# A two-layer token tower: the second factor is stored in 16 bits instead of the product, and the multiplication is done again in the next stage

### What does this kernel compute?

```python
def _L0_ffn_ref(x, w_gate, w_up, w_down):
    def act_qdq(x):                       # round to 16 bits by one scale for the whole tensor
        qmax = 2.0 ** (ACT_BITS - 1) - 1.0
        scale = jnp.maximum(jnp.max(jnp.abs(x)) / qmax, 1e-12)
        return jnp.clip(jnp.round(x / scale), -qmax - 1.0, qmax) * scale
    ...
    x = act_qdq(x)
    up = act_qdq(x @ lpbq_dequant(w_up).T)
    gate = act_qdq(x @ lpbq_dequant(w_gate).T)
    sig = fixed_qdq_u16(jax.nn.sigmoid(gate))
    gate = act_qdq(gate * sig)
    o = act_qdq(gate * up)
    return o @ lpbq_dequant(w_down).T

h = h + _L0_ffn_ref(_layernorm(h, axis=-1), ...)
h = h + _L1_attn_ref(_layernorm(h, axis=-1), ...)    # q, k, v and key scores come from this layernorm
```

### What was edited?

The product stage still multiplies, for the maximum, but keeps the product in one buffer and stores `ui`, the second factor, as int16. The down stage loads `gs` and `ui`; ScalarE rounds `gs` again and widens `ui` to 32 bits, GpSimd multiplies the two, and VectorE's rounding to `oi` reads that product. The loads run five batches ahead where they ran three ahead.

```diff
 # product stage
-        prod = tmp("prod", [P, 2, N])
+        prod = tmp("prod", [P, N])
 ...
-                    wait(sp, S["prod_ready"], at.count(1, 1))
-                    sp.dma_start(at.of(G.prod), prod[:, at.slot]).then_inc(S[f"prod_out{at.slot}"], 16)
+                    wait(sp, S["ui_ready"], at.count(3, 3))
+                    sp.dma_start(at.of(G.ui), ui[:, at.slot]).then_inc(S[f"ui_out{at.slot}"], 16)
 ...
                     wait(act, S["prod_ready"], at.count(1, -1))
+                    wait(act, S[f"ui_out{u}"], at.half(16))
                     act.wait_ge(S[f"gs_in{u}"], at.half(16, 16))
 ...
-                    wait(dve, S[f"prod_out{u}"], at.half(16))
-                    v.tensor_tensor(prod[:, u], gi[:, u], ui[:, u], ALU.mult).then_inc(S["prod_ready"], 1)
+                    v.tensor_tensor(prod[:], gi[:, u], ui[:, u], ALU.mult).then_inc(S["prod_ready"], 1)
 # down stage
-        prod = tmp("prod", [P, 2, N])
+        gs = tmp("gs", [P, 2, N], I32)
+        ui = tmp("ui", [P, 2, N], I16)
+        gi = tmp("gi", [P, 2, N], I32)
+        wide = tmp("wide", [P, 2, N], I32)
+        prod = tmp("prod", [P, 2, N], I32)
 ...
-                def load_prod(at):
+                def load_factors(at):
                     u = at.slot
-                    wait(sp, S["oi_ready"], at.count(1, -1))
-                    sp.dma_start(prod[:, u], at.of(G.prod)).then_inc(S[f"prod_in{u}"], 16)
+                    wait(sp, S["wide_ready"], at.count(1, -1))
+                    sp.dma_start(gs[:, u], at.of(G.gs)).then_inc(S[f"gs_in{u}"], 16)
+                    sp.dma_start(ui[:, u], at.of(G.ui)).then_inc(S[f"ui_in{u}"], 16)
 ...
+                def first_factor(at):
+                    u = at.slot
+                    act.wait_ge(S[f"gs_in{u}"], at.half(16, 16))
+                    wait(act, S["prod_ready"], at.count(1, -1))
+                    a.activation(gi[:, u], gs[:, u], ACT.Copy, scale=unscale[:, 2:3]).then_inc(S["gi_ready"], 1)
+
+                def second_factor(at):
+                    u = at.slot
+                    act.wait_ge(S[f"ui_in{u}"], at.half(16, 16))
+                    wait(act, S["prod_ready"], at.count(1, -1))
+                    a.copy(wide[:, u], ui[:, u]).then_inc(S["wide_ready"], 1)
 ...
                     if has_last:
                         q_copied(at.plus(-1))
-
+                    if at.j is not None or at.off + 4 < NB:
+                        first_factor(at.plus(4))
+                        second_factor(at.plus(4))
+
+                act.wait_ge(S["scale_ready"], 1)
+                for n in range(3):
+                    first_factor(At(n))
+                    second_factor(At(n))
                 high(At(0))
+                first_factor(At(3))
+                second_factor(At(3))
                 high(At(1))
 ...
+                def product(at):
+                    u = at.slot
+                    wait(pool, S["gi_ready"], at.count(1, 1))
+                    wait(pool, S["wide_ready"], at.count(1, 1))
+                    wait(pool, S["oi_ready"], at.count(1, -1))
+                    g.tensor_tensor(prod[:, u], gi[:, u], wide[:, u], ALU.mult).then_inc(S["prod_ready"], 1)
+
+                def body(at):
+                    root(at)
+                    if at.j is not None or at.off + 3 < NB:
+                        product(at.plus(3))
+
+                for n in range(3):
+                    product(At(n))
 ...
                 def quantised(at):
                     u = at.slot
-                    dve.wait_ge(S[f"prod_in{u}"], at.half(16, 16))
+                    wait(dve, S["prod_ready"], at.count(1, 1))
                     wait(dve, S["lo_ready"], at.count(1))
                     v.tensor_scalar(oi[:], prod[:, u], unscale[:, 0:1], None, ALU.mult).then_inc(S["oi_ready"], 1)
```

More of the change, by code:

```diff
@@ L1197, in prod_phase @@
         S = {n: sem("p_" + n) for n in ("gs_in0", "gs_in1", "scale_ready", "summed", "ui_ready",
-                                        "gi_ready", "prod_ready", "prod_out0", "prod_out1", "dve_step", "amax_ready",
+                                        "gi_ready", "prod_ready", "ui_out0", "ui_out1", "dve_step", "amax_ready",
                                         "amax_all")}
@@ L1216, in _ @@
                 for i in range(2):
-                    sp.wait_ge(S[f"prod_out{i}"], 16 * NB // 2)
+                    sp.wait_ge(S[f"ui_out{i}"], 16 * NB // 2)
             @block.tensor
@@ L1263, in body @@
                     wait(dve, S["ui_ready"], at.count(3, 3))
-                    wait(dve, S[f"prod_out{u}"], at.half(16))
-                    v.tensor_tensor(prod[:, u], gi[:, u], ui[:, u], ALU.mult).then_inc(S["prod_ready"], 1)
+                    v.tensor_tensor(prod[:], gi[:, u], ui[:, u], ALU.mult).then_inc(S["prod_ready"], 1)
                     wait(dve, S["prod_ready"], at.count(1, 1))
-                    steps.after(v.tensor_reduce(amax[:, 1:2], prod[:, u], AX.X, ALU.max, apply_absolute_value=True))
+                    steps.after(v.tensor_reduce(amax[:, 1:2], prod[:], AX.X, ALU.max, apply_absolute_value=True))
                     steps.after(v.tensor_tensor(amax[:, 0:1], amax[:, 0:1], amax[:, 1:2], ALU.max))
@@ L1301, in down_phase @@
         norm = Norm(tmp, 1)
-        unscale = tmp("unscale", [P, 2])
+        unscale = tmp("unscale", [P, 3])
         psD = own.enter_context(nc.psum_tensor("dps_down", [P, 2, KT, D], F32))
@@ L1308, in down_phase @@
         S = {n: sem("d_" + n) for n in (
-            "prod_in0", "prod_in1", "h1_in0", "h1_in1", "scale_ready", "oi_ready", "hi_ready", "lo_ready", "summed",
+            "gs_in0", "gs_in1", "ui_in0", "ui_in1", "gi_ready", "wide_ready", "prod_ready", "h1_in0", "h1_in1", "scale_ready", "oi_ready", "hi_ready", "lo_ready", "summed",
             "h2_ready", "x3_ready", "x3_turned", "xT_ready", "kv_summed", "q_summed", "part0_ready", "rest_ready",
@@ L1340, in body @@
                 def body(at):
-                    if at.j is not None or at.off + 3 < NB:
-                        load_prod(at.plus(3))
+                    if at.j is not None or at.off + 5 < NB:
+                        load_factors(at.plus(5))
                     if at.j is not None or at.off + 2 < NB:
@@ L1350, in _ @@
                 for n in range(2):
-                    load_prod(At(n))
+                    load_factors(At(n))
                     load_h1(At(n))
-                load_prod(At(2))
-                over_batches(sp, body, 3, 3)
+                for n in range(2, 5):
+                    load_factors(At(n))
+                over_batches(sp, body, 3, 5)
                 store_scores(At(NB - 2))
@@ L1477, in body @@
                         q_copied(at.plus(-1))
+                    if at.j is not None or at.off + 4 < NB:
[5 more added lines that the diff above has]
+                    second_factor(At(n))
                 high(At(0))
+                first_factor(At(3))
+                second_factor(At(3))
                 high(At(1))
-                over_batches(act, body, 3, 1)
+                over_batches(act, body, 3, 5)
                 body(At(NB))
@@ L1495, in root @@
                     g.tensor_tensor(norm.y[:], norm.var[:], power[:], ALU.pow).then_inc(S["root_ready"], 1)
-                over_batches(pool, root, 4, 2)
+                def product(at):
[10 more added lines that the diff above has]
+                    product(At(n))
+                over_batches(pool, body, 4, 4)
             @block.vector
@@ L1502, in _ @@
                 steps = Steps(dve, S["dve_step"], S["dve_waited"])
+                v.tensor_scalar(unscale[:, 2:3], G.scale[:, 11:12], 2.0**-16, G.scale[:, 4:5], ALU.mult, ALU.mult).then_inc(S["scale_ready"], 1)
                 steps.after(v.tensor_tensor(unscale[:, 0:1], G.scale[:, 7:8], G.scale[:, 10:11], ALU.mult))
@@ L2169, in tower @@
         G.gs = scratch("gated_dram", [NB, P, FT * T], I32)
-        G.prod = scratch("prod_dram", [NB, P, FT * T])
+        G.ui = scratch("up_dram", [NB, P, FT * T], I16)
         G.h2 = scratch("h2_dram", [NB, P, KT * D])
```

### Where does the old version spend its time?

How to read it: one execution, slowest core, us unless ns; L and a number is a source line. 1 busy time by engine, 2 the same in 40 slices (tenths; PEclk the granted TensorE clock), 3 DMA queues, 4 the chain that set the end, 5 groups by cost and what they waited for, 6 DMA issues and landing times. The chain is left out here.

```text
span 3423.8 us, 101105 instructions
## 1 busy us (share of the span) xinstructions
PE 3059.3 (89%) x37075; PEld 2414.2 (71%) x37075; DVE 2670.7 (78%) x4820; ACT 2056.7 (60%) x3176; POOL 613.3 (18%) x484
## 2 busy tenths in 40 slices
PE   1899999999899888799979999998199999999998
PEld 1555555555788677687868888887177777777776
DVE  8566666666566799878868888887889989898996
ACT  2888888888455566577744445444045555555554
POOL 3111111111000477600001111111011111111111
PEclk8999999999999999999989999999599999999999
DMA  1011111111677799899967767775123333333331
GB/s 40 29 43 46 46 43 43 43 43 50 216 263 266 272 334 334 296 344 356 359 230 248 243 241 242 245 245 190 65 92 109 109 109 110 110 110 110 110 110 59
DMA packets 174147, 561.03 MB, mean 164 GB/s; under 512 B 20759, under 2 KB 42762, under 8 KB 174090
## 3 DMA queue, kind: packets, MB, share of 16 engines
q1 hardware_dynamic: 174090, 560.27, 46.2%
HBM read 273.82 MB, written 286.26 MB: 164 GB/s over the span
## 5 line engine op out<-in xcount | busy, mean ns | idle before, releaser
L786 ACT ACTIVATE a_e<-a0ps_scores 128x768 f32<-128x768 f32 x512 | 389.2, 817 | 72.8 <-PE a0ps_scores L673 69.4
L1376 PE MATMUL dps_down<-w_downT_hi,d_ohl 128*128 128x256 f16 x1536 | 276.1, 275 | 18.3 <-DVE d_ohl L1520 18.3
L948 PE MATMUL sps_ps<-x_hi,w_upT_hi 128*128 (+1 forms) x768 | 211.1, 275 | 44.2 <-DVE s_largest L1146 39.3
L948 PE MATMUL pps_ps<-x_hi,w_upT_hi 128*128 (+1 forms) x768 | 210.5, 274 | 35.7 <-ACT p_ui L1241 20.7
L2058 DVE RECIPROCAL b_rec<-bps_sums 128x512 f32<-128x512 f32 x64 | 214.9, 3357 | 32.7 <-DVE b_x L518 24.7
L1172 POOL TENSOR_TENSOR s_gs<-s_gi,s_sig 128x1536 int32<-128x1536 int32 x64 | 221.0, 3454 | 92.0 <-DVE s_sig L1152 92.0
L948 PE MATMUL gps<-x_hi,w_gateT_hi 128*128 (+1 forms) x768 | 210.3, 274 | 10.7 <-DVE x_lo L1034 10.7
L688 PE MATMUL a0ps_values<-a_e,a_xv 128*32 128x256 f32 (+1 forms) x4096 | 219.5, 332 | 0.2 <-ACT a_e L786 0.2
L1376 PE MATMUL dps_down<-w_downT_lo,d_ohl 128*128 128x256 f16 x768 | 211.3, 275 | 0.0
L948 PE MATMUL sps_ps<-x_hi,w_upT_lo 128*128 (+1 forms) x768 | 210.6, 274 | 0.0
L948 PE MATMUL sps_ps<-x_lo,w_upT_hi 128*128 (+1 forms) x768 | 210.5, 274 | 0.0
(11 more groups left out here) (282 smaller groups left out, 8684.0 us busy)
## 6 DMA issues: line engine op xcount, KB each, us to landing
gate_dram<-g_gate SPq DMA_DIRECT2D x64, 768.0 KB, 3.6
s_gate<-gate_dram SPq DMA_DIRECT2D x64, 768.0 KB, 5.2
gated_dram<-s_gs SPq DMA_DIRECT2D x64, 768.0 KB, 3.6
p_gs<-gated_dram SPq DMA_DIRECT2D x64, 768.0 KB, 6.7
prod_dram<-p_prod SPq DMA_DIRECT2D x64, 768.0 KB, 5.0
d_prod<-prod_dram SPq DMA_DIRECT2D x64, 768.0 KB, 5.8
kv_dram<-d_kv SPq DMA_DIRECT2D x64, 768.0 KB, 3.7
b_kv<-kv_dram SPq DMA_DIRECT2D x64, 768.0 KB, 4.7
```

Source lines behind the costliest of these rows:

```text
L786: a.activation(e[:, n % 4], psS[:, 2 * pr:2 * pr + 2, 0:384], ACT.Exp, scale=ATT_SCALE).then_inc(S["exp_ready"], 1)
L948: ins = mm(out[:, t], w[:, dh, t * P:(t + 1) * P], x[:, dh, :], start=n == 0, stop=n == 3 * DH - 1)
L1376: ins = mm(psD[:, u, kt, :], ohl[:, u, part, t, cols], w[:, t, :], start=n == 0, stop=n == 3 * FT - 1)
```

### How fast was the old version?

| what | value |
|---|---|
| median of three runs | 3431.73 us |
| profiled execution: time, span | 3425.55 us, 3423.8 us |
| busy over the span: TensorE, VectorE, ScalarE, GpSimd | 89%, 78%, 60%, 18% |
| product stage: first and last store of `prod` issued | 1461.2, 1738.2 us, so 4.40 us a batch |
| product stage, 1461.2 to 1738.2: TensorE, VectorE, ScalarE busy | 250.11, 231.20, 206.43 of 277 us |
| the same: DMA share, rate | 0.95, 352 GB/s |
| down stage: first matmul | 1750.58 us |
| down stage, 1900 to 2300: TensorE, VectorE, ScalarE, GpSimd busy | 400.00, 339.97, 195.08, 59.66 of 400 us |
| the same: DMA share, rate, granted clock | 0.71, 243 GB/s, 1.00 |

### What was predicted before the run?

Transfers, then VectorE, were taken to bound the product stage, and TensorE the down stage. The terms -17.6 + 6 + 12 summed to about 0, giving 3432 us, with a range of 3415 to 3460 us.

### What happened to the run time?

New time over old: 1.047, so slower.

The changed kernel takes 3592.45 us (median of four runs, 3589.54 to 3599.8). The kernel before, on the same chip, takes 3432.15 us. The ratio is 1.047, 95% interval 1.0452 to 1.0488: about 160 us more. The profiled execution has a span of 3592.3 us, 168.5 us above the one of before.

The account below looks back on a forecast made before the run.

Parts of the forecast that it names:

- The step that failed: Down stage: GpSimd's 3.45 us product fits its free time of about 3.7 us between the root and VectorE's two-stored-tile subtraction.
- The size of the steady term: Down stage, each batch: tight fits of the new ScalarE passes and GpSimd's product together cost 0.1 us, 6 us in all.
- The way to the slower side that was named: Down stage: GpSimd's pass slips onto VectorE's two-input passes, costing 0.5 us a batch, 32 us in place of 6: 3458 us.
- the squeeze: Down stage: tight fit of added work into idle gaps, 0.1 us a batch expected, 0.5 us in the strongest slower case.
- ScalarE's two new passes: Down stage: 3.05 us of added passes fall into ScalarE's 2.87 us gap before the eviction of k and v, fitting within tenths.
- The product stage: 17.6 us less predicted: Product stage: storing 0.39 MB instead of 0.79 MB cuts a transfer-bound batch from 4.40 to 4.12 us, 17.6 us less.
- the next bound: Product stage: once transfers shrink, VectorE's work and about 0.45 us of waits limit a batch to 4.12 us.
- The start of the down stage: 12 us more predicted: Down stage start: three batches' factor passes, 9 us, and a load wait delay the first high part by 12 us, not recovered.

### Why was the prediction wrong?

**The main cause, which the prediction missed.** The kernel became 4.7% slower because GpSimd's new product starts about 0.1 us before VectorE's two passes that write the normalised rows `d_x`, and the first of these then waits until the product ends. The pair takes about 3.8 us in place of 0.73, in each of the 61 batches in which a product follows the root. With the product started behind those two passes, and nothing else altered, the kernel took 3459.2 us instead of 3592.5; with the product cut to two columns it took 3434.7 us; and the old kernel with nothing but an unrelated GpSimd multiplication put there took 3592.5 us. These three show the cause from both sides: the loss goes with the meeting of the two, and comes with it.

**The step that failed: "GpSimd is free from the root until VectorE's subtraction of two stored tiles, about 3.7 us, so this fits too, barely".** The prediction had seen in the silu stage that a VectorE pass can wait for GpSimd (0.96 us stretched to 2.37), and it took the gap to be free without saying why the `d_x` passes inside it would not wait. They stand right behind the root: GpSimd goes straight on to its product and VectorE still has to hear of the root by a semaphore, and GpSimd was first in all 61 batches, by 0.05 to 0.16 us. A silent assumption on one 0.4 us pass was worth 150 us. The Trainium skill, page "SBUF — State Buffer", section "Who interferes with whom", says that tensor_scalar passes in their 2-port mode, and passes with two SBUF inputs beside a GpSimd instruction that reads SBUF, contend with GpSimd, and that the one to issue second "fully blocks" until the first finishes, while a pass with at most one SBUF input outside that mode does not. The traces agree on each form seen: tensor_scalar on `d_x` (0.41 us, up to 3.52) and on the rounding (1.02 to 4.11), two-input subtraction (1.225 to 2.11 on average) wait; passes with one input in PSUM (1.225 and 0.415 us) and a reduction (0.686) do not. The mode itself shows in no trace here, only the wait.

**The size of the steady term: 0.1 us a batch predicted, 155.9 / 61 = 2.56 us measured.** The blocked pair is longer by 3.04 us on average (2 x 1.930 - 0.82), of which the batch shows 2.56, so about 0.5 us came out of VectorE's idle time (from 1900 to 2300 us, 60 us in 41 batches before, 33 us in 32 after). Two weaker forms of the same wait say the same: with half the product the pair was longer by 1.42 us and the batch by 56.2 / 61 = 0.92; with the product behind `d_x` one pass was longer by 0.88 and the batch by 20.6 / 61 = 0.34. TensorE, full before, was down to 347 of 400 us, at a mean granted clock of 0.94 (of its 2.4 GHz level) in place of 1.00. With half the product it stood still in each batch as well, 380 of 400 us busy, and kept 1.00. VectorE waited for TensorE nowhere in that stretch, so the lower clock is no part of the loss.

**The way to the slower side that was named** (GpSimd's pass slips onto two-input passes, 0.5 us a batch, 3458 us) had the mechanism but neither the pass nor the size. With the product behind `d_x` that way comes true, and the kernel takes 3459.2 us; that this is so near 3458 is luck, since the squeeze was 0.34 us a batch and not 0.5, and the product stage gave back 9.5 us and not 17.6.

**ScalarE's two new passes fit.** The prediction gave them 3.05 us for a gap of 2.87 us. With all of them in place and a product of two columns, the down product's stretch took 620.2 us against 620.7 before: no cost.

**The product stage: 17.6 us less predicted, 10.8 less measured.** The direction held. VectorE did not become the next bound, as the prediction's 4.12 us a batch had it. The tile `ui` now feeds a store, and ScalarE waited for the store of two batches earlier before it could begin its next rounding: 58.1 us in 62 batches, where it had waited 66.8 us in 60 for the load. The bytes went down, and by this wait a buffer became the limit; no run with one more buffer tested it. The old kernel with only the multiplication added kept its product stage (292.3 us), all changed ones were at 280 to 281 us.

**The start of the down stage: 12 us more predicted, 14.9 measured.** The order of work was read rightly: ScalarE does the factor passes of three batches before its first pass on `oi`. But the same wait for GpSimd is in the 14.9: the first rounding took 4.11 us in place of 1.02 and the first split subtraction 2.88 in place of 0.96. With two columns of product, where both kept their old times, the start cost 10.7 us more than before.

**What stays open.** The silu stage, which the change does not touch, took 9.5 us longer in the profiled execution. Its length also moved with unchanged code up to the down stage (319.1 us in the old kernel, 323.9 in the old kernel with the multiplication), and the changed kernels had 324.0 to 328.6 us. It goes with ScalarE's waits for its loads in that stage, 104.5, 108.9 and 113.8 us in the old kernel, the old one with the multiplication and the changed one. Why the loads came later stays open; whether the changed DRAM buffer has a part in it was not tried.

### What carries over to other kernels?

Before work is given to an idle GpSimd, list the VectorE passes that can fall into its time, and ask of each what it is. A pass with one operand in PSUM and a reduction of one SBUF tile ran unharmed here; a tensor_scalar pass from SBUF and a pass with two SBUF inputs, started while a GpSimd instruction ran, waited for its end. The price is then what is left of the GpSimd instruction, not the length of the pass. If it has to be there, its start can be placed: one wait that puts it behind the short critical passes gave 133 us back here. A store that reads a working tile can make that tile's buffers a new limit even where it moves fewer bytes.

### What did the runs show of the hardware?

A `d_x` pass of 256 columns takes 0.41 us from SBUF, and so does a pass of 256 columns with a PSUM operand; the durations alone look alike, yet the first waits for GpSimd and the second does not. GpSimd's multiplication hardly suffered from VectorE: 3.41 to 3.47 us in every place, alone or beside other passes. Its root, a 128 x 2 operation, takes 1.4 to 1.5 us where VectorE's rounding pass runs beside it and 0.69 us in the last two batches, where none does. In one batch of the changed kernel, at 2107 us, the rounding started 0.08 us ahead of the root, and the root ended 0.55 us after it: the one that started second came off worse in this direction too.
